# Another order of the token remainders, the third token sum and two weight splits around the first quarters of a cross-attention

### What does this kernel compute?

```python
x = _rmsnorm(hidden_states, ln_weight)
h_q = (x @ w_q.T).reshape(b, lq, H, DH)
h_k = (key_value_states @ w_k.T).reshape(b, lk, H, DH)
h_v = (key_value_states @ w_v.T).reshape(b, lk, H, DH)
score = jnp.einsum('bqhd,bkhd->bhqk', h_q, h_k) + position_bias[None]
score = jnp.where(m, score, -jnp.inf)
score = jnp.where(m, jax.nn.softmax(score, axis=-1), 0.0)
attn = jnp.einsum('bhqk,bkhd->bqhd', score, h_v).reshape(b, lq, H * DH)
out = attn @ w_out.T
return hidden_states + out
```

### Which lines change?

On VectorE the third sum for kt 0 is cut in two: two of its steps stay ahead of quarter 0's end, the last comes after the scores of quarter 1. The second T1 remainder goes ahead of the query remainders of quarter 0's end. The second T4 remainder and the first T3 remainder go from the middle of quarter 1 to its end, ahead of the third sum for kt 1. The splits of the output weights 10 and 11 go from the middle of quarter 1 to the end of quarter 2. On ScalarE the rounded part of the first T3 half goes from the end of quarter 0 to quarter 1, ahead of the moves of its probabilities.

```diff
@@ ScalarE, quarter @@
                     token_hi("T2", 1, tx_raw_rdy, 12)
                     first_quarters_split(10, 12)
                     token_hi("T4", 1, tx_raw_rdy, 14)
+                elif isinstance(c, int) and c == 1:
+                    token_hi("T3", 0, t3_raw, 3)
                 if not tail:
                     if not (isinstance(c, int) and c == 0):
                         moves(c)
...
                         nc.scalar.copy(vals[:, u, q % GROUP, :], J1[:, :]).then_inc(xv_sb, 1)
-                if isinstance(c, int) and c < 2:
-                    token_hi("T3", c, t3_raw, 3 * c + 3)
+                if isinstance(c, int) and c == 1:
+                    token_hi("T3", 1, t3_raw, 6)
@@ VectorE @@
-            def third_sum(kt):
+            def third_sum(kt, first=0, end=3):
 
                 t = tx_raw["T3"]
-                if kt:
+                if kt and first == 0:
                     dve.wait_ge(tx_lo, 7)
-                nc.vector.tensor_tensor(t, x_part(1, 1, kt, 0), x_part(0, 1, kt, 0), ALU.subtract).then_inc(t3_raw, 1)
-                dve.wait_ge(t3_raw, 3 * kt + 1)
-                nc.vector.tensor_tensor(t, t, x_part(1, 1, kt, 1), ALU.add).then_inc(t3_raw, 1)
-                dve.wait_ge(t3_raw, 3 * kt + 2)
-                nc.vector.tensor_tensor(t, t, x_part(0, 1, kt, 1), ALU.subtract).then_inc(t3_raw, 1)
+                steps = [(x_part(1, 1, kt, 0), x_part(0, 1, kt, 0), ALU.subtract), (t, x_part(1, 1, kt, 1), ALU.add),
+                         (t, x_part(0, 1, kt, 1), ALU.subtract)]
+                for k in range(first, end):
+                    if k:
+                        dve.wait_ge(t3_raw, 3 * kt + k)
+                    nc.vector.tensor_tensor(t, *steps[k]).then_inc(t3_raw, 1)
@@ VectorE, quarter, behind the scores @@
                     if isinstance(c, int) and c == 1:
-                        token_lo("T4", 1, 6)
-                        token_lo("T3", 0, 7)
-                        group_rest(10, 12)
+                        third_sum(0, 2, 3)
                     elif isinstance(c, int) and c == 2:
                         token_lo("T3", 1, 8)
@@ VectorE, group @@
                     quarter(g, q, True, True, adds)
                     quarter_end(g, q)
                     if isinstance(c, int) and c == 1:
+                        token_lo("T4", 1, 6)
+                        token_lo("T3", 0, 7)
                         third_sum(1)
+                    elif isinstance(c, int) and c == 2:
+                        group_rest(10, 12)
@@ VectorE, ahead of the first group @@
             quarter(0, 0, False, True)
             token_lo("T2", 0, 2)
             token_lo("T4", 0, 3)
-            third_sum(0)
+            third_sum(0, 0, 2)
+            token_lo("T1", 1, 4)
             quarter_end(0, 0)
-            token_lo("T1", 1, 4)
             token_lo("T2", 1, 5)
             group(0)
```

### What does the profiler show before the change?

The page is one execution under the profiler, slowest core; times in us unless marked ns, Lnnn a source line. Parts: engine busy times, 40 slices in busy tenths (PEclk is TensorE's granted clock), DMA queues, the critical chain, the costliest instruction groups (busy, mean ns, idle before and its releaser), DMA issues.

```text
span 995.5 us, 18146 instructions
## 1 busy us (share of the span) xinstructions
PE 973.3 (98%) x5256; PEld 811.7 (82%) x5256; DVE 755.5 (76%) x2237; ACT 623.5 (63%) x2014; POOL 355.1 (36%) x366
## 2 busy tenths in 40 slices
PE   8999998999999998999999999999999999999897
PEld 7877776788888887888888888888888888888775
DVE  7338788797888788777878778778778678687665
ACT  3127767534353367867867777777777777776642
POOL 2606724665656392420421421421331232131100
PEclk9999999999999999999999999999999999999999
DMA  7201101354444453333433423433432433433102
GB/s 249 64 21 44 54 12 43 118 201 152 167 156 162 148 187 123 128 124 118 140 108 130 154 101 128 144 106 117 160 113 82 164 114 107 148 116 120 64 22 85
DMA packets 70461, 116.81 MB, mean 117 GB/s; under 512 B 9216, under 2 KB 16384, under 8 KB 70400
## 3 DMA queue, kind: packets, MB, share of 16 engines
q1 hardware_dynamic: 68208, 115.39, 34.3%
q10 hardware_dynamic: 2192, 0.67, 0.3%
HBM read 80.91 MB, written 35.13 MB: 117 GB/s over the span
## 4 chain that ended last, share of the span: by engine, by line
PE 89%; DVE 6%; ACT 3%; issue 1%; DMA 0%; SPq 0%; POOL 0%; DVEq 0%; POOLq 0%
PE bank L1752 24%; PE bank L1753 24%; PE bank L1754 24%; PE bank L2032 5%; PE bank L2049 5%; PE bank L1848 2%; PE bank L1887 2%; PE bank L1857 1%; ACT sc L1026 1%; ACT pt L1046 1%; PE bank L2136 1%; DVE sc L1573 1%; PE bank L1760 1%; DVE r_a L1477 0%; DMA acc<-in_x 0%
## 5 line engine op out<-in xcount | busy, mean ns | idle before, releaser
L1046 ACT COPY pt<-blocks 32x128 f32<-32x128 f32 x720 | 213.5, 297 | 59.3 <-DVE blocks L1610 51.6
L561 POOL TENSOR_TENSOR bm<-maskb,pb 128x512 f32<-128x512 bf16 x64 | 79.1, 1237 | 294.2 <-DVE nmx L1550 294.2
L1026 ACT ACTIVATE sc<-sc,nmx 128x128 f32<-128x128 f32 x256 | 99.6, 390 | 71.0 <-DVE nmx L1550 70.3
L1550 DVE CUSTOM_DVE_ANT_0 sc<-bank,bm 128x128 f32<-128x128 f32 x256 | 58.8, 285 | 83.8 <-issue 82.2
L1752 PE MATMUL bank<-r_q,r_c 128*128 128x512 f32 x256 | 105.5, 412 | 1.3 <-ACT vals L1088 1.3
L1752 PE MATMUL bank<-r_q,r_o 128*128 128x512 f32 x256 | 100.7, 394 | 3.0 <-DVE r_o L1592 2.9
L1753 PE MATMUL bank<-r_q,r_c 128*128 128x512 f32 x256 | 100.0, 391 | 0.0
L1754 PE MATMUL bank<-r_q,r_c 128*128 128x512 f32 x256 | 99.9, 390 | 0.0
L1754 PE MATMUL bank<-r_q,r_o 128*128 128x512 f32 x256 | 99.7, 390 | 0.0
L1753 PE MATMUL bank<-r_q,r_o 128*128 128x512 f32 x256 | 99.6, 389 | 0.0
L1503 DVE TENSOR_TENSOR sc<-sc,bank 128x512 f32<-128x512 f32 x98 | 66.0, 685 | 21.5 <-PE bank L1754 21.5
(11 more groups left out here) (266 smaller groups left out, 2614.8 us busy)
## 6 DMA issues: line engine op xcount, KB each, us to landing
queries<-sc SPq DMA_DIRECT2D x62, 256.0 KB, 2.1
ring<-in_xv SPq DMA_DIRECT2D x32, 256.0 KB, 2.7
ring<-in_xk SPq DMA_DIRECT2D x32, 256.0 KB, 2.8
kt<-keys SPq DMA_DIRECT2D x32, 256.0 KB, 2.6
ring<-in_xo SPq DMA_DIRECT2D x32, 256.0 KB, 3.4
kt_b<-keys SPq DMA_DIRECT2D x32, 256.0 KB, 2.7
qt<-queries SPq DMA_DIRECT2D x31, 256.0 KB, 2.8
pt<-queries SPq DMA_DIRECT2D x31, 256.0 KB, 3.0
```

Of the source, the lines that this page charges most:

```text
L561: nc.gpsimd.tensor_tensor(bm[:, q % 2, :, :], maskb[:, HB * n:HB * n + HB, :], pb[:, h, :].unsqueeze(1).broadcast_to((P, HB, P)), ALU.add)\
L1026: nc.scalar.activation(t, t, ACT.Exp, scale=-1.0, bias=nmx[:, 0, b:b + 1], accum_out=sums[:, 0, b:b + 1]).then_inc(xs_exp, 1)
L1046: ins = nc.scalar.copy(pt_b[j * SQ:(j + 1) * SQ, :, i * SQ:(i + 1) * SQ], turned_in[i * SQ:(i + 1) * SQ, j, :, :])
L1550: nc.vector.tensor_tensor_reduce(scb[:, b, :], SX[:, b * P:(b + 1) * P], bm[:, q % 2, b, :], -1.0, BIG, ALU.add, ALU.min, nmx[:, 0, b:b + ...
```

### What were the times without the change?

| what | value |
|---|---|
| median of 3 runs | 997.73 us (997.44 to 997.89) |
| the profiled execution, its own time | 997.64 us |
| span of the profiled execution | 995.5 us |
| granted TensorE clock, mean | 1.0 of full speed |
| TensorE (PE) busy | 973.3 us, 98% |
| VectorE (DVE) busy | 755.5 us, 76% |
| ScalarE (ACT) busy | 623.5 us, 63% |
| GpSimd (POOL) busy | 355.1 us, 36% |
| chain that ended last | PE 89%, DVE 6%, ACT 3%, issue 1% |

### What was predicted before the run?

TensorE, busy for 98% of the span, was taken as the bound, with only about 2.8 us of border waits to win. A lasting 1.0 us gain gave 997.7 - 1.0 = 996.7 us, range 995.6 to 998.1.

### What happened to the run time?

Run time went up by 0.62%.

The kernel takes 1003.84 us after the change (median of 6 runs, 1001.44 to 1005.68) against 997.57 us before: the ratio is 1.0062, 95% interval 1.0049 to 1.0074, so it is slower by 6.2 us. The profiled execution took 1003.76 us, its span is 1001.6 us at a mean granted clock of 0.996 of full speed.

A forecast was written before the change was run, and what follows sets the result against it.

The forecast's parts named there:

- cost nothing: End of quarter 2, VectorE: the moved splits (1.28 us) fit into its 1.50 us idle ahead of the third quarter's scores.
- wait of 1.28 us for the copy of the first values: First quarter, TensorE: scores and copy come 1.1 us earlier, removing nearly all of this wait, given as 1.3 us.
- The remainder r_o: Quarter 1, VectorE: without remainders (3.22 us) and splits (1.28 us) before it, r_o should come about 2.5 us earlier.
- the wait of 1.11 us for it: Quarter 1, TensorE: this wait for r_o goes too; the two remainder waits together were put at 1.3 us.
- waited again at the r_o of quarter 2: Quarter 2, TensorE: it leaves about 1.0 us earlier and waits there again for the rest of its earlier gain.
- the gain at the end of quarter 2: TensorE leaves quarter 2 about 1.0 us earlier: VectorE loses 1.28 us of splits, gains perhaps 0.3 us of waiting.
- the two token remainders as only moved: Ahead of quarter 2's r_o, VectorE: remainders (3.22 us) are still due there, so only the 1.28 us of splits leaves.
- The slower path that I named: T3's second half, made later, holds its query product some 3 us more, giving 999.8 us; chance of slower overall 0.06.

### Why was the prediction wrong?

The prediction was 996.7 us, 1.0 us faster, in a range up to 998.1 us; the kernel takes 1003.84 us.

**What failed** is one step: that the splits of two output weights, moved to the end of quarter 2, "fall into the 1.50 us that VectorE idles ahead of the third quarter's scores" and "cost nothing", with nothing changed behind that point. It asked only whether VectorE has room for the splits. They also end the use of two slots of a ring of four, and the two loads of value weights that go into these slots stand in SyncE's program ahead of the keys of quarter 3. SyncE issued them in the program's order: the held loads at 392.40 us, the keys at 393.38 us. So splits that end at about 393.0 instead of 379.6 us put the issue of the keys from 379.96 to 393.38 us, one microsecond after TensorE had finished quarter 2 and wanted them. This is the main cause, and it is shown from both sides: the splits moved alone in the kernel before gave 1003.95 us (ratio 1.0074, interval 1.0057 to 1.0091), and the whole change with the keys put ahead of the two waiting loads gave 994.18 us (0.9981, 0.9972 to 0.9991).

**How the loss adds up.** TensorE waits 6.49 us for the keys; as the change, splits included, had brought it there 1.77 us ahead of time (its last product of quarter 2 starts at 391.99 instead of 393.76 us), its scores start 4.87 us late. Then it runs at a granted clock of 0.50 (1.2 GHz) until about 402 us, which costs 1.84 us. The Trainium skill, on the page "TensorE: Matmul & The Clock Gate", section "HAM oscillation — how this bites in real kernels", tells of the same pattern, a wait for a transfer after which the next work starts at the lower clock. The trace agrees, with 0.50 in 398 to 402 us against 1.00 in 386 to 392 us.

**What was right.** TensorE's wait of 1.28 us for the copy of the first values vanished: the copy started at 373.45 instead of 374.44 us, 1.0 us earlier where I had taken 1.1. The remainder r_o, which the output projection takes, came 3.2 us earlier in quarter 1 (376.58 against 379.76 us), where I had said 2.5, and the wait of 1.11 us for it went. TensorE waited again at the r_o of quarter 2, for 0.89 us, as forecast.

**What was mis-sized.** I took 1.0 us as the gain at the end of quarter 2: the 1.28 us of splits less 0.3 us of waiting for ScalarE. The trace shows 1.77 us, and the whole change with the keys put ahead of the waiting loads kept 1.9 us to the end. I had taken the two token remainders as only moved, but in their new place, no longer beside GpSimd's masks, they took 1.28 instead of 3.22 us; against that VectorE waited 0.75 us for ScalarE (0.42 and 0.33 us). With the splits alone moved, the output projection of quarter 2 started 1.0 us earlier. The other moves alone show no gain: with the splits put back beside GpSimd's masks the kernel took 995.89 us, a ratio of 1.0 (0.999 to 1.0009), and the same output projection started 0.1 us from where it did before, for there the two splits took 3.24 us instead of 1.28. Only when remainders and splits have both left that stretch does little of VectorE's work run beside the masks.

**The slower path that I named** was another one, the second half of the third token sum holding its query product by 3 us (996.7 and 3 us are 999.7 us, not the 999.8 us that I gave). It did not occur: no wait for it stands in the trace after.

**How it could have been seen.** In the trace before, SyncE's waits show the ring loads (L444) waiting on the splits (L1175) for up to 8.6 us, and its timeline shows the keys issued right behind them. TensorE wanted the keys at 393.99 us; issued at 379.96 they had 14.0 us for a landing of 3.3 us. So about 11 us of delay were free, and the change delays the splits by 13.4 us. With the slower landing (4.8 us in this stretch after the change) only some 9 us were free.

The Trainium skill, on the page "Perfetto Trace Analysis", section "Per-instruction lifecycle: what the profiler-reported window actually captures", says that semaphore waits, and on DMAs the whole data movement, lie outside the reported window. The trace agrees: the keys' issue lasts 0.43 us in the row, and nothing in that row tells that it stood behind loads that waited 21.9 us.

**What stays open.** The times of the changed kernel spread over 4.2 us (1001.44 to 1005.68), those of the kernel before in the same comparison over 0.7 us. What varies between them was not looked into; only one execution has a trace. The cost of the clock was read from the traces and not isolated by a run. How the 1.9 us are shared among the moves other than the splits was not separated.

### What carries over to other kernels?

When work that reads a buffer is moved later, follow the buffer and not only the engine: find the load that refills it, and everything that stands behind that load in the issuer's program. The slack to compare with is that of the first transfer behind it, need minus issue minus landing, not the idle time of the engine that does the work. If the late place is otherwise good, as here, issue the urgent transfers ahead of those that wait for it.

### What did the runs show of the hardware?

After the change nine transfers were issued between 392.4 and 396.9 us: the two held ring loads, and behind them in the list two keys, two queries, a store and two query weights. The first two landed 2.7 us after their issue, the keys behind them after 4.8 us, the rest after 4.9 to 5.8 us. Before, these keys took 3.3 us behind the same two loads, with one transfer close behind them instead of six. That such transfers slow one another is the reading that fits, and no run isolates it; being held back is not needed for it, as in the whole change with the keys put ahead the same keys, asked for at 371.09 us within 3 us of five other transfers, took 4.5 us.

An operation of VectorE on two fp32 inputs, 128x512, takes 0.65 us when it is alone and about 1.6 us beside GpSimd's masks (two splits: 1.28 and 3.24 us; two remainders: 1.28 and 3.22 us). In this kernel, which of the moves is worth something therefore depends on what is left to run in that stretch.
